# A four-block routed-expert network on 8 cores: hand-placed table loads in the routed blocks, and new held-back slots

## The chip, the cores and the metric

One Trainium2 chip, 8 of its cores, one program, no communication between the cores. The metric is device time of the slowest core in microseconds. Each engine of a core (TensorE, or PE; VectorE, DVE; ScalarE, ACT; GpSimd, POOL; SyncE, SP) works off its own list of instructions in order; semaphores join them. Waits, register and branch instructions don't count as busy.

## The reference: what is computed

64 images of 224 x 224 become 64 tokens of 64 numbers each (a two-level Haar transform, resized, times a 7 x 64 matrix). Then come four blocks; each has a mixer over the tokens of an image and a layer of experts, each added to the stream `h`:

```python
h = tok(x)
h = h + attn0(layernorm(h)); h = h + ffn0(layernorm(h))   # 8 experts, routed per image, 128 hidden
h = h + attn1(layernorm(h)); h = h + ffn1(layernorm(h))   # softmax attention; 8 experts, top 2 per token, 64 hidden
h = h + attn2(layernorm(h)); h = h + ffn2(layernorm(h))   # exp / cumulated sums; 8 experts, top 2, 256 hidden
h = h + attn3(layernorm(h)); h = h + ffn3(layernorm(h))   # 8 heads, linear; 16 experts, top 2, 128 hidden, relu
```

The experts of blocks 0, 1 and 2 use gelu, those of block 3 relu. The top-2 weights need one tanh for each group of tokens. The mixers of blocks 1 and 2 use exp.

## The kernel before, in words

**Front.** Tokens and block 0's mixer are computed on every core for all 64 images (to about 165 us of the span). Then each core keeps its own 8 images, 512 tokens, as 4 tiles of 128, in two groups (g = 0, 1) of two tiles.

**Routed blocks.** A block works its experts off in steps `(n, g, c)`: block, group, chunk of 128 hidden numbers, 8, 4, 16 and 16 chunks for blocks 0 to 3. A step has an up projection on TensorE (L1383: two fp32r products, with the high and the low part of the weights), the activation on ScalarE (`expert_act`, L1410), a down projection on TensorE (L1394, four matmuls), and on VectorE the products with the routing weights, added to `HO` or `XO` (L1435). The up projections run over three banks of PSUM, so TensorE can be up to three steps ahead of the activation. Every expert is computed for every token.

**Mixers, routing and finish.** For each block and group one thread holds the mixer, the norm, the routing and the bias product (`a0_` to `a3_` for each engine), and one the finish (`finish_dve`, `finish_pool`): statistics and scaling of the block's result, which is what the next mixer starts from. In block 1's mixer VectorE takes the maximum of the scores and subtracts it (L1695, L1696), ScalarE's Exp follows (L1679), then sums, a transpose, the product with the values, and VectorE's division and addition (L1704, L1707). In block 2's, ScalarE makes four shifted copies of the transposed tokens (L1790, L1791), TensorE the keys, VectorE clips them (L1814), and ScalarE takes Exp twice (L1796, L1797). The routing: tokens transposed (L526), split in high and low (L537 on ScalarE, L543 on VectorE), logits (L1541), `top2_first` on VectorE, Tanh on ScalarE (L1573), `top2_second` on VectorE (L477 to L483), transposed weights (L1587, copied at L1593), and a bias product (L1444, added at L1454).

**Order.** Nothing is scheduled at run time. `plan()` goes through slots t = 0, 1, 2, ...: in each it gives out at most one step and lets each thread that may go on do its next piece (an offset), in an order by kind and group, if banks of the ring (5, 6, 7) that the piece claims are free. `HELD_BACK` holds a piece back by so many slots: `(n, n, g, offset)` for mixers, `('finish', n, g, offset)`, `('step', n, g, c)`. What comes out is AT (the slot of each piece), BANKS and SLOT (of the steps). Each engine then walks the slots and issues what is its own. TensorE takes a thread's piece at the slot of its offset; the others one slot after the offset ahead:

```python
self.slots = {o: slots[o - 1] + 1 if drains and o else t for o, t in slots.items()}
```

In a slot ScalarE takes the threads first, then the step's activation, then casts of block 3's weights (`split_quarter_of_3_act`, from slot SPLIT_FROM[0] on, four of them); GpSimd subtracts for the low part of these (`split_eighth_of_3_pool`, from SPLIT_FROM[1] on, eight, each behind the cast that it needs); VectorE splits block 2's weights from SPLIT_FROM[2] on.

**Tables.** ScalarE's functions lie in tables, and a load (ACT_TABLE_LOAD) stands in the program where the next function isn't in the loaded one. The program has seven: Sigmoid, Exp and Gelu by `load_table` (L562, an activation of one column, which has no wait), Exp in block 1's mixer (L1679), Gelu at block 1's first step (L1410), Exp in block 2's mixer (L1796), Gelu at block 2's first step (L1410). Copies and casts, Tanh and Relu need no load of their own where they stand. `expert_act` waits for the down projection three steps back and for its up projection, then comes the automatic load; Exp at L1796 waits for the two banks and for the clip, then comes its load.

Of the kernel before, what the change touches and what calls it, by code (L numbers as in the profile page):

```python
# [36 lines left out]
def build(nc, a, out):  # L37
    ctx = ExitStack()
    with ctx:
# [84 lines left out]
        def w1_part(n, low, c, count=1):  # L124
# [43 lines left out]
        RING = (5, 6, 7)  # L168


        HELD_BACK = {('finish', 0, 0, 5): 1, ('finish', 0, 0, 7): 2, ('finish', 1, 1, 4): 6, ('finish', 1, 1, 7): 1,
                    ('finish', 3, 0, 1): 7, ('finish', 3, 0, 3): 1, ('finish', 3, 0, 5): 1,
                    ('finish', 3, 1, 4): 2, ('finish', 3, 1, 6): 2, ('finish', 3, 1, 8): 3,
                    ('step', 0, 0, 1): 1, ('step', 0, 0, 2): 4, ('step', 0, 1, 3): 1, ('step', 2, 0, 12): 1,
                    ('step', 2, 1, 4): 1, ('step', 3, 0, 9): 3, ('step', 3, 1, 5): 2, (0, 0, 0, 3): 4,
# [7 lines left out]


        def plan():
# [375 lines left out]
        def load_table(column, function):  # L561
            nc.scalar.activation(TABLE[:, column:column + 1], HALFPOW[:, 0:1], function)  # L562
# [205 lines left out]

        HIGH_EARLY = 0

        SPLIT_FROM = (10, 9, 2)

        FRONT_CLAIMS = {"tok": [(0, "rows", 1, 1), (1, "yt", 1, 2), (2, "z", 1, 3)],
                        "prep": [(0, "f", 1, 1), (4, "xic", 2, 6), (6, "u", 1, 8), (6, "q", 1, 99)],
# [627 lines left out]

        def expert_act(s, k):
            n, g, c = STEPS[k]
            if n == 2 and g == 0 and c == 0:
                s.wait_ge(s_b1a, 1)
            if k >= 3:
                s.wait_ge(s_down, k - 2)
            s.wait_ge(s_up, k + 1)
            nc.scalar.activation(HB[:, k % 3, :], PS[:, ZBANKS[k % 3], 0:2 * GC], GELU[n], bias=w[f"b1_{n}"][:, c:c + 1]  # L1410
                                 ).then_inc(s_hact, 1)
# [372 lines left out]
        def a2_act(s, g):  # L1784
            XPS, RT_, KK, KV, RR, DN = a2_buffers(g)
            yield 1
            bank = ring.wait_filled(s, ("x", 2, g))
            for b in range(2):
                src = PS[64 * b:64 * b + 64, bank, 0:GC]
                nc.scalar.copy(XPS[0:64, b, :], src)  # L1790
                ins = nc.scalar.copy(tile3(XPS[64:128, b, :])[:, :, 1:NT], tile3(src)[:, :, 0:NT - 1])  # L1791
            ins.then_inc(ring.drain(("x", 2, g)), 1)
            yield 3
            x = ring.wait_filled(s, ("k", 2, g))
            s.wait_ge(s_kin, g + 1)
            nc.scalar.activation(KK, KK, ACT.Exp).then_inc(s_kexp, 1)  # L1796
            nc.scalar.activation(by_row(RR), krv_bank(x)[:, :, :, 64:128], ACT.Exp, scale=-1.0).then_inc(s_rexp, 1)  # L1797
            yield 8
            copy_bank(s, ("r", 2, g), RT_)
            yield 13  # L1800
            split_tokens_act(s, 2, g)
            yield 15
            route_tanh(s, 2, g)
            yield 17
            route_copy(s, 2, g)
# [413 lines left out]
```

## Time and profile before

| what | time |
|---|---|
| median of 3 runs | 322.77 us (318.79 to 322.87) |
| the profiled execution | 320.8 us, its slowest core's span 319.0 us |
| spans of the 8 cores | 311.2 to 319.0 us |
| busy on core 1: TensorE, VectorE, ScalarE, GpSimd | 241.8, 197.6, 164.7, 90.9 us |

All rows are of core 1, the slowest. Times count from its first instruction. A row of a timeline has the start, the length, the engine, the line, the operation with what it writes and reads, the count, and in brackets how long the engine was idle ahead of it and who released it.

### The profile page before, as it was taken

The page shows a single profiled execution, that of the slowest core. Times are in us where ns is not written, and L with a number is a line of the kernel's source. Part 1 is how long each engine was busy: PE and PEld are TensorE (multiplying, and loading weights), DVE is VectorE, ACT ScalarE, POOL GpSimd, SP SyncE. Part 2 cuts the span into 40 slices and gives each one's busy share as a digit, 9 for nine tenths or more (in the row PEclk, how much of TensorE's full clock was granted, in tenths as well). Part 3 has the DMA queues.
Part 4 walks back from the last instruction along what each step waited for, and adds up shares of the span by engine and source line. Part 5 has one row for each costly group of instructions (what it writes and reads, how often), then busy time and mean ns, then how long its engine had stood idle before and what let it go on. Part 6 is the DMA issues. An engine that isn't in the chain of part 4 may idle for free.

```text
span 319.0 us, 7385 instructions; the slowest of 8 cores (311.2 to 319.0 us)
## 1 busy us (share of the span) xinstructions
PE 241.8 (76%) x2874; PEld 178.7 (56%) x2874; DVE 197.6 (62%) x600; ACT 164.7 (52%) x267; POOL 90.9 (29%) x99
## 2 busy tenths in 40 slices
PE   0365879379988967667997984686679899799793
PEld 0021416348667534333896862574369878777692
DVE  0020336539889999874725896788563745856764
ACT  1020225627777999989724743424244545445351
POOL 7000223425188863992020542001210000001010
PEclk9975899859999999978955996558556999999878
DMA  6999999910100374201222000000000000000000
GB/s 129 249 233 248 234 235 226 225 37 3 29 11 21 99 252 117 61 0 21 115 59 77 3 1 0 3 0 0 0 3 0 0 2 1 3 0 2 0 11 8
DMA packets 11538, 21.67 MB, mean 68 GB/s; under 512 B 7264, under 2 KB 8560, under 8 KB 10352
## 3 DMA queue, kind: packets, MB, share of 16 engines
q1 hardware_dynamic: 11504, 21.20, 27.2%
q8 instruction: 23, 0.38, 0.5%
q14 instruction: 11, 0.09, 0.1%
HBM read 19.75 MB, written 0.39 MB: 63 GB/s over the span
## 4 chain that ended last, share of the span: by engine, by line
PE 45%; DVE 14%; DMA 12%; issue 11%; ACT 10%; POOL 5%; SPq 0%; POOLq 0%; DVEq 0%; ACTq 0%
DMA IMAGES<-in_x 12%; PE PS L1394 10%; PE PS L1383 5%; PE PS L1127 5%; ACT XT L1106 4%; PE PS L873 3%; POOL XT L1071 2%; PE PS L494 2%; PE PS L1541 1%; PE PS L1170 1%; ACT BIG L1410 1%; DVE XS L543 1%; PE PS L1444 1%; PE PS L666 1%; PE PS L942 1%
## 5 line engine op out<-in xcount | busy, mean ns | idle before, releaser
L1394 PE MATMUL PS<-p_w,BIG 128*128 128x128 f32 x352 | 63.0, 310 | 8.1 <-ACT BIG L1410 3.3
L1394 PEld LDWEIGHTS PS<-p_w,BIG 128*128 128x128 f32 x352 | 53.6, 218 | 12.2 <-ACT BIG L1410 9.8
L1410 ACT ACTIVATE BIG<-PS,p_b 128x256 f32<-128x256 f32 x88 | 40.7, 474 | 33.4 <-PE PS L1383 32.5
L1383 PE MATMUL PS<-XS,WSPLIT 128*128 128x256 f32 x176 | 45.4, 359 | 2.1 <-DVE XS L543 2.1
L1106 ACT ACTIVATE BIG<-BIG 128x1408 f32<-128x1408 f32 (+3 forms) x22 | 34.8, 1596 | 6.9 <-DVE BIG L1071 5.9
L1106 ACT ACTIVATE XT<-XT 128x1408 f32<-128x1408 f32 (+3 forms) x22 | 34.4, 1596 | 3.1 <-DVE XT L1071 3.1
L1383 PEld LDWEIGHTS PS<-XS,WSPLIT 128*128 128x128 f32 x176 | 31.1, 229 | 5.3 <-DVE XS L543 2.2
L1071 DVE TENSOR_TENSOR BIG<-p_w,PS 128x1024 f32<-128x1024 f32 (+4 forms) x33 | 33.0, 1041 | 0.1
L1127 PE MATMUL PS<-XT,p_w 128*32 128x64 f32 (+7 forms) x512 | 22.9, 321 | 11.7 <-issue 6.7
L1071 POOL TENSOR_TENSOR XT<-p_w,WORK 128x640 f32<-128x640 f32 (+3 forms) x17 | 25.0, 1477 | 23.4 <-PE PS L1127 23.4
L873 PE MATMUL PS<-IMAGES,p_rowmap 112*32 112x448 f32 x112 | 16.8, 727 | 17.8 <-DMA IMAGES<-in_x 17.8
L1071 DVE TENSOR_TENSOR XT<-p_w,PS 128x1024 f32<-128x1024 f32 (+3 forms) x27 | 28.3, 1083 | 2.1 <-PE PS L1127 2.1
L416 POOL TENSOR_TENSOR SMALL<-MV,HALFPOW 128x2 f32<-128x2 f32 x10 | 7.0, 702 | 61.9 <-DVE MV L405 61.9
L1127 PEld LDWEIGHTS PS<-XT,p_w 128*32 128x32 f32 x512 | 13.5, 126 | 19.6 <-issue 9.1
L1127 PE MATMUL PS<-BIG,p_w 128*32 128x64 f32 (+7 forms) x512 | 20.0, 293 | 5.2 <-ACT BIG L1106 5.2
L393 POOL TENSOR_TENSOR LNS<-LNS,HALFPOW 128x8 f32<-128x8 f32 x5 | 8.7, 1733 | 48.0 <-DVE LNS L384 48.0
L1435 DVE SCALAR_TENSOR_TENSOR HO<-PS,BIG,HO 128x64 f32<-128x64 f32 x64 | 14.4, 277 | 11.0 <-PE PS L1394 10.2
L906 ACT COPY BIG<-PS 128x448 f32<-128x448 f32 x6 | 3.2, 532 | 31.3 <-PE PS L873 29.9
L1435 DVE SCALAR_TENSOR_TENSOR XO<-PS,BIG,XO 128x64 f32<-128x64 f32 x64 | 14.9, 277 | 6.4 <-PE PS L1394 6.2
L1127 PEld LDWEIGHTS PS<-BIG,p_w 128*32 128x32 f32 x512 | 12.2, 112 | 11.1 <-ACT BIG L1106 6.5
L1071 POOL TENSOR_TENSOR BIG<-p_w,WORK 128x896 f32<-128x896 f32 (+3 forms) x11 | 16.2, 1478 | 7.3 <-DVE WORK L1001 2.7
L873 PEld LDWEIGHTS PS<-IMAGES,p_rowmap 112*32 112x32 f32 x112 | 4.3, 135 | 24.3 <-issue 18.3
(253 smaller groups left out, 425.7 us busy)
## 6 DMA issues: line engine op xcount, KB each, us to landing
IMAGES<-in_x SPq DMA_DIRECT2D x7, 1568.0 KB, 22.0
p_w<-in_w SPq DMA_DIRECT2D x2, 1024.0 KB, 5.0
XT<-in_x SPq DMA_DIRECT2D x1, 1568.0 KB, 27.8
p_w<-in_w SPq DMA_DIRECT2D x2, 544.0 KB, 4.6
LNB<-XA SPq DMA_DIRECT2D x32, 32.0 KB, 9.4
p_w<-in_w SPq DMA_DIRECT2D x3, 256.0 KB, 4.3
p_w<-in_w SPq DMA_DIRECT2D x1, 512.0 KB, 4.8
p_w<-in_w SPq DMA_DIRECT2D x1, 288.0 KB, 3.7
```

The costliest lines, as they stand in the source:

```text
L393: nc.gpsimd.tensor_tensor(deviation, stat(st, 2, g, n), HALFPOW[:, 0:n], ALU.pow).then_inc(S["rstd"], 1)
L416: nc.gpsimd.tensor_tensor(stat(st, 3, g), MV[:, TJ * g:TJ * g + TJ, 1], HALFPOW[:, 0:TJ], ALU.pow).then_inc(S["rstd"], 1)
L494: ins = nc.tensor.matmul(turned[:, :, s2], XQ[q][:, 2 * s2:2 * s2 + 2, :].rearrange("p s e -> p (s e)"), w["own_of"][:, block(q, 64)], sta ...
L873: ins = nc.tensor.matmul(PS[32 * g:32 * g + 32, b, 0:448], w["rowmap"][:, c, :], images[0:112, 2 * g:2 * g + 2, c, :], start=c == 0, stop= ...
L906: copy(YS[:, u % 2], PS[:, b, 0:448].rearrange("p (i w) -> p i w", i=2)).then_inc(s_ys, 1)
L1071: return tensor_tensor(gate_half(x, half), u, c, ALU.add)
L1106: nc.scalar.activation(GATE[x % 4][:, 0:n], GATE[x % 4][:, 0:n], ACT.Sigmoid).then_inc(s_gate, 1)
L1127: ins = nc.tensor.matmul(score_half(q, half)[32 * g:32 * g + 32], w["w0"][:, k, :], gate[:, p - first + h, par], start=k == 0 and half == ...
L1383: ins = nc.tensor.matmul(PS[:, ZBANKS[k % 3], 0:2 * GC], w1_part(n, low, c), XS[:, g, :], start=low == 0, stop=low == 1)
L1394: ins = nc.tensor.matmul(PS[:, YBANKS[Y_OF[k] % 2], block(j, P)], HB[:, k % 3, block(TI * (j % 2) + j // 2, P)], down_weights(n, c), start ...
L1410: nc.scalar.activation(HB[:, k % 3, :], PS[:, ZBANKS[k % 3], 0:2 * GC], GELU[n], bias=w[f"b1_{n}"][:, c:c + 1]).then_inc(s_hact, 1)
L1435: nc.vector.scalar_tensor_tensor(out=acc, in0=PS[:, YBANKS[Y_OF[k] % 2], block(2 * j + i, D)], scalar=combine_weights(n, g)[:, j, e:e + 1] ...
```

## The change

Two calls of `load_table` are added: Gelu ahead of the first step of blocks 1 and 2, in front of all waits of that step, and Exp in block 2's mixer behind the shifted copies of group 0, in front of the waits of Exp. 27 entries of `HELD_BACK` change, and two numbers of `SPLIT_FROM`. The plan grows from 171 to 176 slots (in an empty slot nothing is issued). Worked through, the order on the engines changes so:

- ScalarE: casts of block 3's weights one slot sooner, so the first stands ahead of step (0, 0, 5) instead of behind it; block 1: the high parts of group 0's tokens ahead of group 1's Exp; block 2: the shifted copies of group 0 ahead of the activation of step (1, 1, 3) instead of behind it (that step goes from slot 47 to 48, the piece stays at 48), copies of the transposed weights two or three steps later (group 0) or sooner (group 1); block 3: group 0's Tanh ahead of step (2, 1, 15), its copied weights ahead of step (3, 0, 3) instead of behind (3, 0, 6).
- TensorE: block 1's first transpose ahead of the last down projection of block 0; group 0's logits ahead of group 1's transposed scores, step (1, 0, 0)'s up projection ahead of group 1's output product; group 1's tokens and logits each behind one more down projection; block 2's first transpose ahead of up (1, 1, 3) and down (1, 1, 1), the keys ahead of down (1, 1, 2); in blocks 2 and 3 weights, tokens and biases between other steps. Group 0's weights and bias of block 3 move from within group 1's attention to behind downs (3, 0, 0) and (3, 0, 1).
- VectorE: block 1: group 0's maximum ahead of the finish of block 0's group 1, its sums ahead of that finish's scale; group 0's scale ahead of group 1's maximum, its routing ahead of group 1's sums; the products of step (1, 0, 3) and the finish's statistics of group 0 ahead of the first half of group 1's routing; group 0's clip of block 2 ahead of the products of step (1, 1, 2). Biases of blocks 2 and 3 move with TensorE's.
- GpSimd: all eight subtractions ahead of the finish of block 0's group 0.

```diff
@@ -168,18 +168,18 @@
         RING = (5, 6, 7)
 
 
-        HELD_BACK = {('finish', 0, 0, 5): 1, ('finish', 0, 0, 7): 2, ('finish', 1, 1, 4): 6, ('finish', 1, 1, 7): 1,
-                    ('finish', 3, 0, 1): 7, ('finish', 3, 0, 3): 1, ('finish', 3, 0, 5): 1,
-                    ('finish', 3, 1, 4): 2, ('finish', 3, 1, 6): 2, ('finish', 3, 1, 8): 3,
-                    ('step', 0, 0, 1): 1, ('step', 0, 0, 2): 4, ('step', 0, 1, 3): 1, ('step', 2, 0, 12): 1,
+        HELD_BACK = {('finish', 0, 0, 5): 1, ('finish', 0, 0, 7): 2, ('finish', 0, 0, 8): 3, ('finish', 1, 0, 8): 1,
+                    ('finish', 1, 1, 3): 1, ('finish', 1, 1, 4): 5, ('finish', 2, 1, 8): 1,
+                    ('finish', 3, 0, 1): 8, ('finish', 3, 0, 5): 1, ('finish', 3, 1, 2): 4,
+                    ('finish', 3, 1, 6): 5, ('step', 0, 0, 1): 1, ('step', 0, 0, 2): 4, ('step', 0, 1, 3): 1,
+                    ('step', 0, 1, 4): 1, ('step', 2, 0, 12): 1, ('step', 2, 0, 5): 1, ('step', 2, 1, 14): 1,
                     ('step', 2, 1, 4): 1, ('step', 3, 0, 9): 3, ('step', 3, 1, 5): 2, (0, 0, 0, 3): 4,
                     (0, 0, 0, 5): 1, (0, 0, 1, 3): 4, (0, 0, 1, 4): 3, (0, 0, 1, 6): 3, (1, 1, 0, 12): 1,
-                    (1, 1, 0, 7): 2, (1, 1, 0, 8): 1, (1, 1, 1, 13): 1, (1, 1, 1, 14): 1, (1, 1, 1, 15): 1,
-                    (1, 1, 1, 2): 2, (1, 1, 1, 5): 1, (2, 2, 0, 12): 1, (2, 2, 0, 14): 3, (2, 2, 0, 15): 1,
-                    (2, 2, 0, 18): 4, (2, 2, 0, 2): 1, (2, 2, 0, 8): 9, (2, 2, 0, 9): 3, (2, 2, 1, 1): 5,
-                    (2, 2, 1, 13): 5, (2, 2, 1, 14): 1, (2, 2, 1, 15): 2, (2, 2, 1, 16): 4, (2, 2, 1, 17): 1,
-                    (2, 2, 1, 18): 2, (3, 3, 0, 12): 4, (3, 3, 0, 13): 1, (3, 3, 0, 15): 8, (3, 3, 1, 13): 3,
-                    (3, 3, 1, 3): 1, (3, 3, 1, 4): 1, (3, 3, 1, 9): 1}
+                    (1, 1, 0, 7): 2, (1, 1, 0, 8): 1, (1, 1, 1, 13): 1, (1, 1, 1, 14): 1, (1, 1, 1, 2): 2,
+                    (1, 1, 1, 5): 1, (2, 2, 0, 12): 1, (2, 2, 0, 14): 6, (2, 2, 0, 15): 3, (2, 2, 0, 18): 4,
+                    (2, 2, 0, 8): 10, (2, 2, 0, 9): 1, (2, 2, 1, 1): 5, (2, 2, 1, 12): 1, (2, 2, 1, 13): 4,
+                    (2, 2, 1, 14): 1, (2, 2, 1, 16): 4, (2, 2, 1, 17): 2, (2, 2, 1, 18): 2, (3, 3, 0, 12): 2,
+                    (3, 3, 0, 15): 8, (3, 3, 1, 13): 3, (3, 3, 1, 3): 1, (3, 3, 1, 4): 1, (3, 3, 1, 9): 1}
 
 
         def plan():
@@ -768,7 +768,7 @@
 
         HIGH_EARLY = 0
 
-        SPLIT_FROM = (10, 9, 2)
+        SPLIT_FROM = (9, 4, 2)
 
         FRONT_CLAIMS = {"tok": [(0, "rows", 1, 1), (1, "yt", 1, 2), (2, "z", 1, 3)],
                         "prep": [(0, "f", 1, 1), (4, "xic", 2, 6), (6, "u", 1, 8), (6, "q", 1, 99)],
@@ -1402,6 +1402,8 @@
 
         def expert_act(s, k):
             n, g, c = STEPS[k]
+            if n in (1, 2) and g == 0 and c == 0:
+                load_table(1, ACT.Gelu)
             if n == 2 and g == 0 and c == 0:
                 s.wait_ge(s_b1a, 1)
             if k >= 3:
@@ -1790,6 +1792,8 @@
                 nc.scalar.copy(XPS[0:64, b, :], src)
                 ins = nc.scalar.copy(tile3(XPS[64:128, b, :])[:, :, 1:NT], tile3(src)[:, :, 0:NT - 1])
             ins.then_inc(ring.drain(("x", 2, g)), 1)
+            if g == 0:
+                load_table(0, ACT.Exp)
             yield 3
             x = ring.wait_filled(s, ("k", 2, g))
             s.wait_ge(s_kin, g + 1)
```

## Rows read from the trace of the kernel before

**Rows 1.** Cores: first to last instruction, mean granted clock of TensorE.
```profile
core 1: 319.0 us, clock 0.842
```

**Rows 2.** Stretches of 5 us of core 1: length, busy us (instructions) by engine, granted clock, DMA.
```profile
190.00:195.00 5.00, 1.61 (x25) 1.10 (x29) 3.96 (x20) 2.62 (x6) 1.40 (x2) 0.91 0.00 0
195.00:200.00 5.00, 3.03 (x31) 1.88 (x31) 2.75 (x12) 1.61 (x6) 0.70 (x1) 0.50 0.00 0
240.00:245.00 5.00, 5.00 (x24) 4.78 (x24) 1.48 (x6) 1.94 (x5) 0.00 (x0) 0.50 0.00 0
265.00:270.00 5.00, 5.00 (x43) 4.36 (x43) 2.33 (x12) 2.61 (x7) 0.70 (x1) 1.00 0.01 2
300.00:305.00 5.00, 5.00 (x23) 4.48 (x21) 2.52 (x13) 1.19 (x4) 0.00 (x0) 0.50 0.00 0
```

**Rows 3.** Groups by line, ScalarE: count, busy us, mean ns, idle before and its releaser.
```profile
L1410 ACT ACT_TABLE_LOAD x2 | 2.6, 1283 | 1.9 <-PE PS L1383 1.9
...
L562 ACT ACTIVATE TABLE<-HALFPOW 128x1 f32<-128x1 f32 x3 | 0.6, 202 | 0.0
```

**Rows 4.** The chain of waits from 165 to 235 us: start, us, what.
```profile
220.04 1.28 ACT L1796
```

**Rows 5.** Timeline of ScalarE: start, us, line, operation, idle before and its releaser.
```profile
202.28 0.20 ACT L1573 ACTIVATE RV<-RV 128x2 f32<-128x2 f32 x1 [1.97 <-DVE RV L457]
203.33 1.28 ACT L1410 ACT_TABLE_LOAD   x1 [0.85 <-PE PS L1383]
204.62 1.20 ACT L1410 ACTIVATE BIG<-PS,p_b 128x256 f32<-128x256 f32 x3
...
216.67 0.47 ACT L1410 ACTIVATE BIG<-PS,p_b 128x256 f32<-128x256 f32 x1
217.16 0.26 ACT L1790 COPY XM<-PS 64x128 f32<-64x128 f32 x1
...
217.97 0.26 ACT L1791 COPY XM<-PS 64x126 f32<-64x126 f32 x1
...
220.04 1.28 ACT L1796 ACT_TABLE_LOAD   x1 [1.81 <-DVE XM L1814]
221.33 0.31 ACT L1796 ACTIVATE XM<-XM 128x128 f32<-128x128 f32 x1
...
233.84 0.20 ACT L1573 ACTIVATE RV<-RV 128x2 f32<-128x2 f32 x1 [0.37 <-DVE RV L457]
235.09 1.28 ACT L1410 ACT_TABLE_LOAD   x1 [1.05 <-PE PS L1383]
236.39 1.20 ACT L1410 ACTIVATE BIG<-PS,p_b 128x256 f32<-128x256 f32 x3
```

**Rows 6.** Timeline of VectorE and GpSimd in block 1's mixer.
```profile
193.07 0.25 DVE L1695 TENSOR_REDUCE RV<-PS 128x2 f32<-128x128 f32 x1
...
193.97 0.54 DVE L421 TENSOR_SCALAR XO<-HO,MV,SMALL 128x64 f32<-128x64 f32 x2 [0.32 <-POOL SMALL L416]
...
195.49 0.29 DVE L1704 TENSOR_TENSOR LNB<-PS,RV 128x128 f32<-128x128 f32 x1 [0.60 <-PE PS L1656]
...
196.87 0.70 POOL L416 TENSOR_TENSOR LNS<-MV,HALFPOW 128x2 f32<-128x2 f32 x1 [2.94 <-DVE MV L405]
...
197.84 0.29 DVE L1695 TENSOR_REDUCE RV<-PS 128x2 f32<-128x128 f32 x1 [1.05 <-PE PS L1639]
...
198.38 0.53 DVE L421 TENSOR_SCALAR XO<-HO,MV,LNS 128x64 f32<-128x64 f32 x2
```

**Rows 7.** Timeline of VectorE at the end of block 1.
```profile
213.22 0.86 DVE L1435 SCALAR_TENSOR_TENSOR HO<-PS,BIG,HO 128x64 f32<-128x64 f32 x4
...
214.12 0.35 DVE L401 BATCH_NORM_STATS2 BN<-HO 128x6 f32<-128x64 f32 x2
...
215.91 0.53 DVE L421 TENSOR_SCALAR XO<-HO,MV,SMALL 128x64 f32<-128x64 f32 x2
```

**Rows 8.** The chain of waits from 235 us on, block 3's attention.
```profile
282.70 0.41 PE PS L1444 x2
```

## The prediction

> **What bounds the kernel now.** I read the cores first: core 1 is the slowest, 319.0 us, and all that follows is that core [rows 1]. Its profiled execution took 320.8 us in all, 1.8 us around the span. Next the stretches of 5 us: in the routing of block 1, from 190 us, no engine is full. TensorE works 1.61 us of the first 5 us there and 3.03 of the next, and its granted clock goes from 0.91 to 0.50 (1.2 GHz); where the experts run densely it is 5.00 of 5 us, at 0.50 or 1.00 [rows 2]. So the routing is bound by a chain of small operations that hop between engines, the experts by TensorE. Last the engines' timelines in the routing. Three table loads stand behind a wait: two in front of the first Gelu of blocks 1 and 2, one in front of the first Exp of block 2's mixer; the chain of waits runs through the last one in full [rows 3 to 5].
>
> **The planner.** The change has two parts, and they meet. I worked the planner through for both tables of held-back slots; it is plain list scheduling, and all it sets is the order in which each engine is given its instructions. TensorE, VectorE, ScalarE and GpSimd each keep most of their order; what changes is in the section on the change.
>
> **Tables, first Gelu of block 1.** Now Tanh ends at 202.28 + 0.20 = 202.48, the up projection arrives at 203.33, the load follows, Gelu starts at 204.62 [rows 5]. A load without a wait starts at 202.48 and takes 1.28, and the dummy activation behind it, 0.20 long, overlaps with its neighbour by half (an estimate): 203.86, so 0.75 us sooner, if nothing else moved. But the order moves too. Block 1's normalised tokens of group 0 start at 198.38, behind the max and subtraction of group 1, which waited until 197.84 for TensorE; GpSimd had the deviation at 196.87 + 0.70 = 197.57 [rows 6]. The new order puts group 1's pair behind: 0.8 us. The order also puts group 0's pair (193.07) ahead of the finish of block 0, so that the finish's last scale moves from 193.97 to about 194.3, but the mixer's output at 195.49 no longer waits for TensorE and starts right behind, at 194.85: 0.6 us. Sum 1.4. The first up projection also passes the second group's output matmuls and comes some 0.8 sooner still (an estimate), near 201.1, when Tanh (202.48 - 1.4) has just ended. So the load by hand hides nothing there, and Gelu starts near 202.45 with or without it.
>
> **What that is worth at the end of block 1.** The next thing late is VectorE, not ScalarE. The last scaling of group 0 (0.86) and the statistics behind it (0.35, and as much again for their aggregate) now stand between the two halves of group 1's routing; the finish's normalisation comes at 215.91 [rows 7]. They move ahead of the first half, into time that the 1.4 us opened; the first half itself starts as now, since it follows group 1's logits. The finish comes 1.6 us sooner, at 214.3. Block 2's first transpose is now queued behind a step's down projection and moves ahead of it, worth 0.35: ScalarE's four shifted copies start at 215.2 instead of 217.16, 1.95 sooner.
>
> **Tables, Exp of block 2.** Here the parts collide. One more held slot in block 0 pushes the fourth step of block 1's group 1 from slot 47 to 48. The mixer of block 2, group 0, has its transposes at slot 47 in both plans, and ScalarE's piece of a thread runs one slot after the piece before: its copies, and the new Exp load behind them, are at 48. Within a slot ScalarE takes threads first, the step's Gelu after. So the order, now Gelu, copies, Exp [rows 5], becomes copies, Exp load, Gelu, Exp. The automatic loads stand where the function's table changes [rows 3, 5]; so Gelu gets a load of its own, and Exp its load again behind the wait as now. With the copies from 215.2 to 216.27: load 1.28 and 0.1 of the dummy, 217.65; load, 218.95; Gelu 0.47, 219.4; load, 220.7. Exp starts at 220.7 against 221.33: of the 1.95 only 0.6 is left. Bounds: without the gain in order Exp would come at 218.23 + 1.38 + 1.28 + 0.47 + 1.28 = 222.65, 1.3 later than now; with the hand load effective it would start when VectorE's clip is ready, about 217.8, 3.5 sooner. I take the 0.6 sooner, as it follows each row. The late Gelu delays the last step of block 1 by 2.3 us, but its sums are wanted only for group 1's mixer, some 5 us on; that mixer is 0.5 to 0.6 sooner too.
>
> After each of the loads in the rows the next activation starts within 0.02 us of the load's end (204.61 to 204.62, 221.32 to 221.33, 236.37 to 236.39) [rows 5]. The Trainium skill, page "ScalarE: Activation LUTs", section "What ACT_TABLE_LOAD costs", adds a drain to each switch that doubles it, 2.66 us in all; by it the three loads in a row would put Exp some 4.1 us later than my 220.7 (an estimate from the page), and the kernel behind where it is now. This trace does not agree: its rows show no such gap, and I go by them.
>
> **Tables, first Gelu of block 2.** Nothing in the order moves: Tanh ends at 233.84 + 0.20, a load from there ends at 235.32, Gelu at 235.45 instead of 236.39: 0.95 us, and TensorE's first down projection waits for it. With the 0.6: block 2's experts start 1.55 sooner. Bounds 0 (if the up projections came later) and 1.3.
>
> **Later blocks.** In block 2 the moved weights, tokens and biases stay within stretches where TensorE is full, at 5.00 of 5 us [rows 2]: the same work in another order, 0 with 0.3 either way. In block 3 group 0's bias product leaves the attention of group 1, where it stands on the chain for 0.41 [rows 8], and goes to where TensorE waits for VectorE anyway: 0.4 less. The casts of block 3's weights start one slot sooner, each 0.61 long, between Gelus that wait for TensorE; GpSimd's halves then follow a little sooner, ahead of two additions that have slack: 0, with 0.25 either way. GpSimd and SP are passed by nothing else, and no DMA moves. The changed banks of the ring are drained before they are claimed again.
>
> **Sum.** 0.6 + 0.95 + 0.4 = 1.95: the profiled 320.8 becomes 318.9. The four times known are 318.8, 320.8, 322.8 and 322.9, with 321.8 in the middle; 1.9 below that is my time, 319.9. A measurement can tell about 2% here, 6.4 us; this is 0.6%.
>
> **Rivals.**
> *The load by hand holds* (the step's Gelu doesn't come between, or shares the table): Exp 3.5 sooner, 3.5 + 0.95 + 0.4 = 4.85, so 317. Against it: the automatic load at 235.09 follows an Exp, with only copies and a Tanh between [rows 5].
> *The clock stays up in block 1.* TensorE's clock falls at 194, after its thin stretch; the new order makes that less thin. At 240 us 24 matmuls took 5.00 us, at 265 us 43 [rows 2], so if the 3.03 of 5 us of the stretch at 195 hold on to 213, some 10.9 us of TensorE, they would shrink by 10.9 x 19/43 = 4.8: 315.1. Against it: 195 to 200 us would still have the same few matmuls.
> *Order gives nothing.* If VectorE waits where I have it working, block 1 ends as now, Exp comes 1.3 later, and 0.95 and 0.4 just pay it back: 321.8, no change.
> *Slower: the clock falls once more in block 3.* At 300 to 305 us it is 0.50 in the midst of the experts, behind a routing of group 1 that held TensorE up [rows 2]; group 0's routing, at 271 to 275, has the same shape and stays at 1.00 now, and the new order moves a projection out of it. A step is six matmuls: 6 x 5.00/24 = 1.25 us at 0.50, 6 x 5.00/43 = 0.70 at 1.00. Each step at the lower level costs 0.55; from the fourth on the gain is gone; nine steps, 5 us: 324.9.
> *ScalarE stays busy behind a load*, for as long again as the load's own 1.28: three times 1.28 at Exp and once at block 2's Gelu, 5.1 later than forecast: 325.0. For it speaks no row; against it the 0.02 us behind three loads [rows 5]. It is what the section of the Trainium skill named above says.
>
> **Chances.** Forecast 0.56 (its own range 317.5 to 322.5); load holds 0.06; clock up 0.10; order nothing 0.10; clock down 0.16; busy behind a load 0.02. Range 314.5 to 324.8: down to the clock that stays up, up to nine slow steps. Faster beyond the bound, below 316.3, needs the clock, or the load with luck: 0.11. Slower beyond it needs two such falls: 0.05. Within: 0.84.
>
> **What would show it.** In the changed profile: nine table loads, not seven, three of them within 5 us around the fourth step of block 1's group 1, in the order Exp, Gelu, Exp; Exp about 3 us behind the clip's end; the load in front of block 2's Gelu directly behind Tanh, and the Gelu no more than 0.4 behind its up projection; max and subtraction ahead of the finish in block 1; no bias product within group 1's attention of block 3. I am wrong if Exp directly follows the clip, if the clock of 195 to 210 us reads 1.00, or if block 2's experts do not start 1 to 2 us sooner against block 1's start.

## The result and the profile after

The changed kernel takes 317.55 us (median, 316.64 to 319.63), the kernel before beside it 322.56. The ratio is 0.9885, 95% interval 0.9842 to 0.9927: 3.7 us, where 1.9 was forecast. It lies within the range. The whole interval lies below 1, but the gain is smaller than the 2% that a measurement can tell. The size is off by a factor of two, and the working misses two terms. Ratios here and below are estimated from executions in the faster of the two states in which this program runs and are not quotients of the medians, and e1, whose profiled execution fell in the slower state, has no row of marks.

The profiled execution took 319.63 us. Its slowest core:

```profile
core 1: 317.8 us, clock 0.852
```

against [rows 1] that is 1.2 us less, but the two spans can't be compared as they are: in this execution core 1 came to its first Gelu of block 0 at 176.01 us, before the change at 172.26, since its images arrived later. So from here on marks count from each core's first Gelu of block 0, in ScalarE's timeline.

The groups of ScalarE's table loads on core 1 (count, busy us, mean ns, idle before), to be held against [rows 3]:

```profile
L562 ACT ACT_TABLE_LOAD x6 | 7.7, 1283 | 0.9 <-PEq L2213 0.8
...
L1681 ACT ACT_TABLE_LOAD x1 | 1.3, 1283 | 0.0
L1412 ACT ACT_TABLE_LOAD x1 | 1.3, 1283 | 0.0
L1800 ACT ACT_TABLE_LOAD x1 | 1.3, 1283 | 0.0
```

Nine loads, not seven. Three of those at L562 are the new calls; at L1412 the two automatic loads ahead of the first Gelus are gone, and a new one stands ahead of the fourth step's Gelu; the one of block 2's Exp, now L1800, is still there. The timeline of ScalarE on core 1 shows where they stand, and answers to [rows 5]:

```profile
205.12 0.20 ACT L1575 ACTIVATE RV<-RV 128x2 f32<-128x2 f32 x1 [0.17 <-DVE RV L457]
205.34 1.28 ACT L562 ACT_TABLE_LOAD   x1
206.64 0.20 ACT L562 ACTIVATE TABLE<-HALFPOW 128x1 f32<-128x1 f32 x1
206.75 1.19 ACT L1412 ACTIVATE BIG<-PS,p_b 128x256 f32<-128x256 f32 x3
...
219.55 0.26 ACT L1792 COPY XM<-PS 64x128 f32<-64x128 f32 x1 [0.28 <-PE PS L1530]
...
220.37 0.26 ACT L1793 COPY XM<-PS 64x126 f32<-64x126 f32 x1
220.65 1.28 ACT L562 ACT_TABLE_LOAD   x1
...
222.15 1.28 ACT L1412 ACT_TABLE_LOAD   x1
223.45 0.47 ACT L1412 ACTIVATE BIG<-PS,p_b 128x256 f32<-128x256 f32 x1
223.94 1.28 ACT L1800 ACT_TABLE_LOAD   x1
225.23 0.31 ACT L1800 ACTIVATE XM<-XM 128x128 f32<-128x128 f32 x1
...
238.41 0.20 ACT L1575 ACTIVATE RV<-RV 128x2 f32<-128x2 f32 x1 [0.37 <-DVE RV L457]
238.63 1.28 ACT L562 ACT_TABLE_LOAD   x1
...
240.03 1.19 ACT L1412 ACTIVATE BIG<-PS,p_b 128x256 f32<-128x256 f32 x3
```

Three things are to be read here. The loads in front of the first Gelus now start right behind Tanh. Exp, Gelu, Exp are loaded in a row within 5 us, as forecast, and Exp starts 5.68 behind the first copy (forecast 5.5; before 4.17). And from the copies to Tanh it is 18.86 us, where [rows 5] have 16.68: whatever came sooner at the copies is lost by there. The chain of waits through that stretch (start, us, what) says where:

```profile
221.03 1.62 PE PS L1750 x4
222.64 0.85 PE PS L1394 x4
223.50 0.72 PE PS L1446 x2
224.22 1.17 PE PS L1394 x4
225.46 0.34 DVE HO L1437 x2
...
226.36 0.36 DVE BN L401 x2
226.86 0.15 DVE MV L405
227.02 0.16 DVE XM L1822
```

ScalarE's loads and the Exp at L1800 are not in it. It runs through TensorE's last products of block 1 and through VectorE, where the product of key and value (L1822) is queued behind the last scaling and its statistics, and starts only at 226.93, long after the Exp pair's end at 225.71.

The stretches of 5 us, 3.75 later than [rows 2] since the core was that much later (length, TensorE busy us and count, granted clock, DMA):

```profile
193.75:198.75 5.00, 2.42 (x36) 1.00 0.00 0
198.75:203.75 5.00, 2.76 (x24) 0.63 0.00 0
243.75:248.75 5.00, 5.00 (x40) 0.93 0.00 0
...
303.75:308.75 5.00, 4.84 (x42) 1.00 0.04 8
```

The clock still falls in block 1's routing. But where block 2's experts had 24 matmuls at 0.50, there are now 40 at 0.93, and in block 3 the stretch at 0.50 is gone.

### The profile page after: what moved, and what is told of

It reads as the page before. It is cut to its first block, busy times and chain, and to the rows that moved or that the text cites. A ratio compares the mean times of both kernels' runs of the same rounds, so it can differ in the third digit from the quotient of the medians.

```text
span 317.8 us, 7389 instructions; the slowest of 8 cores (308.3 to 317.8 us)
## 1 busy us (share of the span) xinstructions
PE 243.9 (77%) x2874; PEld 178.8 (56%) x2874; DVE 198.0 (62%) x600; ACT 167.4 (53%) x272; POOL 91.1 (29%) x99
## 4 chain that ended last, share of the span: by engine, by line
PE 41%; DVE 18%; DMA 15%; issue 10%; ACT 9%; POOL 5%; SPq 1%; POOLq 0%; DVEq 0%; ACTq 0%
DMA IMAGES<-in_x 15%; PE PS L1394 9%; PE PS L1127 6%; PE PS L1383 4%; ACT XT L1106 3%; POOL XT L1071 2%; PE PS L494 2%; PE PS L1141 2%; PE PS L942 2%; PE PS L873 2%; DVE HO L1437 1%; PE PS L1170 1%; PE PS L666 1%; DVE XS L543 1%; PE PS L1543 1%
## 5 line engine op out<-in xcount | busy, mean ns | idle before, releaser
L1394 PE MATMUL PS<-p_w,BIG 128*128 128x128 f32 x352 | 62.5, 307 | 6.3 <-ACT BIG L1412 2.3
L1394 PEld LDWEIGHTS PS<-p_w,BIG 128*128 128x128 f32 x352 | 52.7, 214 | 11.0 <-ACT BIG L1412 8.7
L1412 ACT ACTIVATE BIG<-PS,p_b 128x256 f32<-128x256 f32 x88 | 40.2, 473 | 31.2 <-PE PS L1383 30.2
L1383 PE MATMUL PS<-XS,WSPLIT 128*128 128x256 f32 x176 | 44.0, 350 | 2.2 <-DVE XS L543 2.2
L1383 PEld LDWEIGHTS PS<-XS,WSPLIT 128*128 128x128 f32 x176 | 29.9, 221 | 5.2 <-DVE XS L543 2.2
L1127 PE MATMUL PS<-BIG,p_w 128*32 128x64 f32 (+7 forms) x512 | 21.6, 305 | 5.7 <-ACT BIG L1106 5.2
L906 ACT COPY BIG<-PS 128x448 f32<-128x448 f32 x6 | 3.2, 532 | 34.2 <-PE PS L873 32.4
## 6 DMA issues: line engine op xcount, KB each, us to landing
XT<-in_x SPq DMA_DIRECT2D x1, 1568.0 KB, 30.3
```

Source lines behind the costliest of these rows:

```text
L1127: ins = nc.tensor.matmul(score_half(q, half)[32 * g:32 * g + 32], w["w0"][:, k, :], gate[:, p - first + h, par], start=k == 0 and half == ...
L1383: ins = nc.tensor.matmul(PS[:, ZBANKS[k % 3], 0:2 * GC], w1_part(n, low, c), XS[:, g, :], start=low == 0, stop=low == 1)
L1394: ins = nc.tensor.matmul(PS[:, YBANKS[Y_OF[k] % 2], block(j, P)], HB[:, k % 3, block(TI * (j % 2) + j // 2, P)], down_weights(n, c), start ...
```

## The experiments

All times stand against the kernel before on the same chip. Marks are medians over the eight cores of the profiled execution, in us from the first Gelu of block 0; a block's length is from its first activation to that of the next block, or the end (block 3's first activation is the 57th of the 88 that the steps have on ScalarE). The last column counts the cores whose granted clock falls to 0.50 within block 3 (stretches of 1 us).

| kernel | median us | ratio, 95% interval | Gelu of 1 | copies | Exp of 2 | Tanh of 2 | Gelu of 2 | block 2 | block 3 | end | falls |
|---|---|---|---|---|---|---|---|---|---|---|---|
| before | 322.56 | 1 | 32.4 | 44.9 | 50.0 | 62.5 | 65.0 | 36.9 | 44.6 | 146.3 | 5 |
| changed | 317.55 | 0.9885 (0.9842 to 0.9927) | 31.0 | 43.8 | 49.4 | 62.6 | 64.2 | 35.4 | 42.5 | 142.5 | 2 |
| e2 | 317.25 | 0.9856 (0.9799 to 0.9912) | 30.6 | 43.5 | 48.4 | 62.4 | 64.9 | 35.4 | 42.5 | 143.0 | 0 |
| e3 | 316.16 | 0.9830 (0.9777 to 0.9883) | 30.7 | 43.5 | 48.4 | 62.4 | 64.0 | 35.3 | 42.5 | 142.5 | 3 |
| e4 | 317.44 | 0.9865 (0.9812 to 0.9918) | 31.0 | 43.8 | 47.4 | 62.6 | 64.2 | 35.5 | 42.5 | 142.5 | 2 |
| e5 | 316.58 | 0.9852 (0.9814 to 0.9891) | 31.0 | 43.8 | 49.5 | 62.6 | 65.2 | 35.1 | 42.5 | 142.9 | 0 |
| e6 | 320.31 | 0.9944 (0.9907 to 0.9982) | 30.7 | 43.5 | 49.2 | 62.4 | 64.0 | 36.4 | 44.6 | 145.0 | 8 |
| e7 | 317.30 | 0.9859 (0.9815 to 0.9903) | 31.7 | 44.7 | 47.6 | 60.4 | 62.0 | 35.2 | 42.5 | 139.7 | 2 |
| e8 | 317.56 | 0.9869 (0.9822 to 0.9917) | 30.7 | 43.5 | 47.1 | 63.1 | 64.7 | 35.1 | 42.5 | 142.7 | 2 |
| e9 | 318.22 | 0.9916 (0.9880 to 0.9952) | 30.7 | 43.5 | 49.2 | 62.0 | 63.6 | 35.7 | 42.5 | 142.2 | 0 |
| e10 | 317.44 | 0.9873 (0.9824 to 0.9922) | 30.3 | 43.1 | 48.8 | 60.5 | 62.1 | 37.2 | 42.5 | 141.8 | 1 |
| e11 | 319.47 | 0.9920 (0.9886 to 0.9954) | 30.7 | 43.5 | 49.2 | 62.4 | 64.0 | 35.3 | 44.7 | 144.0 | 8 |
| e12 | 317.82 | 0.9868 (0.9817 to 0.9918) | 31.2 | 44.9 | 47.8 | 59.2 | 60.8 | 36.6 | 42.5 | 139.9 | 0 |

**e1: the loads alone**, in the kernel before, its order kept.

```diff
+            if n in (1, 2) and g == 0 and c == 0:
+                load_table(1, ACT.Gelu)
...
+            if g == 0:
+                load_table(0, ACT.Exp)
```

> The kernel before with the two load calls alone; its old order has the fourth step's Gelu of block 1's group 1 ahead of the shifted copies, so here the load of Exp is not undone. Times of places are counted from a core's first Gelu of block 0. My theory (each load is worth what it no longer adds behind its wait): Gelu of block 1 0.75 us sooner than before, Exp of block 2 another 1.3, Gelu of block 2 another 0.95; 3.0 us in all, ratio to before 0.991, seven loads in the trace. If in addition the early Gelu load in front of block 2 is what lets TensorE's clock rise about 2 us sooner there, 0.985. Rival (only the new order counts, the loads are hidden or undone): 0.998 to 1.002.

317.81 us, 0.9834 (0.9769 to 0.9898). In the old order the loads do what they say: the last step's Gelu stands ahead of the copies, nothing comes between the load of Exp and Exp, and on core 3 Exp starts at 218.58, directly behind the clip's end at 218.47.

**e2: the order alone**, the changed kernel without the three calls.

```diff
-            if n in (1, 2) and g == 0 and c == 0:
-                load_table(1, ACT.Gelu)
...
-            if g == 0:
-                load_table(0, ACT.Exp)
```

> The changed kernel without its two load calls: only the new order. My theory: seven loads, none between the fourth step's Gelu and the copies; Exp of block 2 about 0.9 us sooner than in the changed kernel (it has one load behind the clip instead of three in a row), Gelu of block 2 0.95 later against its up projection; by these two the same as the changed kernel, 0.988 to before; with the clock of block 2 rising 2 us later as before, 0.994. Rival (the loads carry the gain): 0.998 to 1.002. Rival (the order carries all, the loads only cost): 0.985 or less.

317.25 us. Either half alone can't be told apart from both together; they don't add. Block 1's Gelu stands at 30.6 without the load and at 30.7 with it on the cores that reach that place alike, so there the load indeed hides nothing.

**e3 and e4: the load of Exp left out, and moved behind the step's Gelu.** e3 drops the second call of the change; e4 moves it:

```diff
             nc.scalar.activation(HB[:, k % 3, :], PS[:, ZBANKS[k % 3], 0:2 * GC], GELU[n], bias=w[f"b1_{n}"][:, c:c + 1]
...
+            if (n, g, c) == (1, 1, 3):
+                load_table(0, ACT.Exp)
...
-            if g == 0:
-                load_table(0, ACT.Exp)
```

> The changed kernel with the Gelu loads and without the Exp load by hand. My theory: two loads fewer than the changed kernel, Exp of block 2 0.9 us sooner, and VectorE's wait for the late last step of block 1 gone as well, 0.3 to 0.6 more; 316.3 us where the changed kernel has 317.6, ratio to before 0.984. Rival (the three loads in a row lie beside other work and cost nothing): 0.9885, as the changed kernel.

> The changed kernel with its Exp load moved behind the fourth step's Gelu of block 1's group 1, so that the order is copies, Gelu, load, Exp. My theory: seven loads; the load lies beside TensorE's keys and VectorE's clip, Exp starts right behind the clip, 2.1 to 2.2 us sooner than in the changed kernel; 2.2 to 2.7 us of the time, 315.1, ratio to before 0.979. Rival (Exp is not on the path there): 0.9885. Rival (what is won at Exp is lost to TensorE's clock in block 2): 0.984 to 0.9885.

On cores that reach the copies alike, e4 brings Exp 2.1 us sooner (47.1 for 49.2) and e3 0.8. Tanh of block 2 doesn't move in either. (e3's ratio is near the 0.984 of its theory, but its interval overlaps the changed kernel's, and the end of the median core is the same 142.5.) ScalarE and VectorE of e4, core 4:

```profile
209.20 0.47 ACT L1412 ACTIVATE BIG<-PS,p_b 128x256 f32<-128x256 f32 x1
...
209.69 1.28 ACT L562 ACT_TABLE_LOAD   x1
...
211.70 0.31 ACT L1800 ACTIVATE XM<-XM 128x128 f32<-128x128 f32 x1 [0.52 <-DVE XM L1818]
...
214.01 0.86 DVE L1439 SCALAR_TENSOR_TENSOR HO<-PS,BIG,HO 128x64 f32<-128x64 f32 x4 [0.64 <-PE PS L1394]
...
215.47 0.25 DVE L1822 TENSOR_TENSOR XM<-XM,PS 128x128 f32<-128x128 f32 x1
```

One load suffices here and Exp follows the clip, yet L1822 starts 7.37 behind the first copy (208.10), to the hundredth as in the changed kernel on core 0 (210.85 to 218.22). The scaling at 214.01 waited for TensorE. So Exp is not on the path in the new order, and three loads in a row cost nothing.

**e5: without the Gelu load of block 2.**

```diff
-            if n in (1, 2) and g == 0 and c == 0:
+            if n == 1 and g == 0 and c == 0:
```

> The changed kernel without the Gelu load by hand ahead of block 2's first Gelu (block 1's and the Exp's stay). Times count from each core's first Gelu of block 0. Theory of the prediction: the automatic load follows the up projection, so that Gelu starts 0.95 later, about 65.3 where the changed kernel has 64.0 to 64.5, and everything behind it is 0.95 later: 318.5 where the changed kernel has 317.55. Rival, the clock decides in block 2: the wait of TensorE for this Gelu, some 1.1 us, also puts off the return of its clock to 1.00 (at 67 to 70 in the changed kernel) by 2 us or more, and the end comes 2 to 3 us later: 320.

Gelu comes 0.94 later, as expected of it. The end is 0.4 later, and the time is not: 0.9852 against 0.9885, intervals overlapping. The clock's return isn't put off.

**e6 and e7: the slots halved.** Both have all loads. e6 has the new slots of blocks 0 and 1 and the old ones of blocks 2 and 3, e7 the reverse (an entry of `HELD_BACK` belongs to the block that it names). With e1 (old, old) and the changed kernel (new, new) that is a square.

```diff
e6, against the changed kernel: the entries below for e11, and
-('finish', 3, 0, 1): 8, ('finish', 3, 1, 2): 4, ('finish', 3, 1, 6): 5, (3, 3, 0, 12): 2,
+('finish', 3, 0, 1): 7, ('finish', 3, 0, 3): 1, ('finish', 3, 1, 4): 2, ('finish', 3, 1, 6): 2,
+('finish', 3, 1, 8): 3, (3, 3, 0, 12): 4, (3, 3, 0, 13): 1,
e7, against the changed kernel:
-('finish', 0, 0, 8): 3, ('finish', 1, 0, 8): 1, ('finish', 1, 1, 3): 1, ('finish', 1, 1, 4): 5, ('step', 0, 1, 4): 1,
+('finish', 1, 1, 4): 6, ('finish', 1, 1, 7): 1, (1, 1, 1, 15): 1,
-        SPLIT_FROM = (9, 4, 2)
+        SPLIT_FROM = (10, 9, 2)
```

> The changed kernel with the held-back slots of blocks 2 and 3 as before the change; those of blocks 0 and 1, the loads and the weight splits as changed. Theory: the fall of TensorE's clock within block 3 (at 127 to 130 on seven of eight cores before, on two of eight after) comes from the slots of blocks 2 and 3 (group 0's bias product and weights within group 1's attention); so it is back on at least five cores, and the end comes 0.8 to 1.5 later than in the changed kernel, about 318.5; block 2's clock returns at 67 to 70 as there. Rival: block 3's fall follows from how block 2 begins; then it stays away, and the time is the changed kernel's within 0.5 us.

> The changed kernel with the held-back slots of blocks 0 and 1 and the weight splits as before the change; the slots of blocks 2 and 3 and the loads as changed. Theory: block 1 ends as in the kernel with loads only (TensorE's clock at 1.00 from 42 to 45 or longer on half the cores, Tanh of block 2 at 60.3 to 63.2), block 2's clock returns at 66 to 72, and block 3 keeps 1.00 on at least six cores, so the end is 0.8 to 1.5 sooner than with loads only: 316.5. Rival: block 3's fall is there as with loads only, 317.8.

(Before the change the clock falls in block 3 on five of eight cores; the seven in the expectation of e6 is a wrong count.) Blocks 2 and 3: in the changed kernel block 2 is 1.0 shorter than in e6 and block 3 2.1, and two cores fall in block 3 instead of eight; e7 has nearly the same two lengths. Blocks 0 and 1: against e7 the copies of the changed kernel come 0.9 sooner, and Tanh of block 2 2.2 later. With the new slots there, the ratio goes from 0.9834 to 0.9944 with the old slots behind (intervals apart), from 0.9859 to 0.9885 with the new ones (not told apart). Where they differ is TensorE's clock: on five of e7's cores it is back at 1.00 from 42 to 52, in the changed kernel on one core, from 47 to 50. First e7's core 0, then the changed kernel's, the 5 us from 45 on:

```profile
217.02:222.02 5.00, 3.19 (x18) 1.00 0.00 0
```

```profile
212.32:217.32 5.00, 4.79 (x16) 0.50 0.00 0
```

**e8: VectorE's product first.** e4, and in `blocks_dve` block 2's group 0 goes on to its reciprocal ahead of the last scaling of block 1.

```diff
+                if t - DOWN_AFTER - 1 in STEP_IN and STEP_IN[t - DOWN_AFTER - 1] == late:
+                    running[len(BLOCKS) + BLOCKS.index((2, 0))].run(t + 1)
+                    expert_scale(v, late)
...
```

> As e4 (the Exp load behind the step's Gelu), and on VectorE the product of key and value, the divisor and its reciprocal of block 2's group 0 are put ahead of the last scaling of block 1 and the statistics behind it. Theory: Exp is ready 2 us early but VectorE has two pieces queued in front of the product; with them behind, the numerator comes 1.2 us sooner (limited by the running sum, which TensorE has behind the last down projection), and Tanh of block 2 stands at 61.2 where e4 and the changed kernel have 62.4 (from the first Gelu of block 0); group 1's mixer is about 1.5 later, and hidden. Rival, TensorE at its lower clock sets the place of Tanh: it stays at 62.4. If it moves, the end moves by 0 to 1.2: 316.3 to 317.5.

A miss. The product starts 5.31 behind the first copy instead of 7.37, but the scaling and the statistics now stand between the reciprocal and the numerator, which is where it was (8.85 behind the copy, 8.84 in the changed kernel); group 1's finish, pushed back, holds up TensorE, and Tanh is 0.5 later. The two pieces have to be somewhere in that stretch.

**e9, e10 and e12: the clock by itself.** Matmuls are added whose result nobody reads, in front of waits on TensorE in the mixers (nine in block 2; thirteen in block 1 and nineteen in block 2; e12 has e7's slots, thirteen and twenty-two).

```diff
+        def fill(pe, n, count):
+            k = STEPS.index((n, 0, 0))
+            pe.wait_ge(s_hact, k - 2)
+            for _ in range(count):
+                nc.tensor.matmul(PS[:, ZBANKS[k % 3], 0:P], w["I"][:, :], w["I"][:, :], start=True, stop=True)
...
```

> The changed kernel with nine matmuls more on TensorE (128x128, identity by identity, into a bank that nothing reads until it is overwritten) in front of the waits of block 2's two mixers, where TensorE stands idle. Theory: the order of the change is worth what it is worth because of TensorE's clock, which in block 2's routing stays at 0.50 until 67 to 70 us behind the first Gelu of block 0; with the engine busier there, the clock comes back before or soon after block 2's first Gelu (64), and since the 4 to 6 us of experts at 0.50 shrink to somewhat over half, the end comes 1.5 to 2.5 sooner: 315.5. Rival: the extra matmuls only stand in front of the chain's own, up to 0.4 each where they outlast the wait; the clock returns where it did, and the end comes 0 to 1.5 later: 318.3.

> As e9 with nineteen such matmuls in block 2's mixers, and thirteen in block 1's, where the clock falls from 1.00 to 0.50 at 22 to 25 us. Theory: the clock no longer falls there, or falls later; block 1's experts (TensorE busy for some 14 us at 0.50, from 30 to 44) then end 4 to 6 us sooner, and block 2's begin at 1.00: the end 5 to 8 us sooner, 311. Rival: the fall comes all the same, the extra matmuls then take 0.40 instead of 0.20 each and put the chain back by 1 to 3 us: 319.5.

> The kernel of e7 (all loads, blocks 0 and 1 in the order of before, blocks 2 and 3 in the new one) with thirteen extra matmuls in block 1's mixers and twenty-two in block 2's, as in e10. Theory: e7's five good cores reach the end at 139.7 from the first Gelu of block 0 with the clock at 0.50 from 52 to 66; if that stretch stays at 1.00, block 2 begins some 1.5 us sooner and its first steps shrink by 1 to 2: ends at 137 to 140 on most cores, 314.5 in all. Rival: the clock falls in the last stretch of block 2's routing anyway, as in e9 and e10, and the ends stay at 139.5 to 143: 317.

In e9 the clock returns at 58 to 60 instead of 67 to 70, and falls again at 61 to 63, ahead of block 2's first steps. In e10 it falls at 28 to 33 instead of 22 to 25, returns at 46 to 52, and falls once more at 62 to 67 on six cores. Stretches of e10, core 0, whose zero is 165.26:

```profile
190.26:195.26 5.00, 3.14 (x34) 1.00 0.00 0
...
200.26:205.26 5.00, 3.90 (x16) 0.50 0.00 0
...
215.26:220.26 5.00, 4.24 (x30) 1.00 0.01 3
...
230.26:235.26 5.00, 4.86 (x25) 0.69 0.00 0
```

From the first Gelu of block 0 to 140 us on, the changed kernel's cores are at 0.50 for about 48 to 53 us, those of e10 for 21 to 42, those of e12 for 24 to 31. The end moved by 0.7 in e10, and in e12 it comes 0.2 later than in e7. Block 1's experts, still mostly at 0.50, last 12.8 from Gelu to copies with and without the extra matmuls. What they gain ahead of Tanh (2.1 in e10) is given back in block 2, whose first steps meet the lower clock (37.2 long instead of 35.4). Neither theory held: the clock can be moved, but the loss moves with it.

**e11: block 2's slots alone as before.**

```diff
-('finish', 2, 1, 8): 1, ('step', 2, 0, 5): 1, ('step', 2, 1, 14): 1, (2, 2, 0, 14): 6, (2, 2, 0, 15): 3,
-(2, 2, 0, 8): 10, (2, 2, 0, 9): 1, (2, 2, 1, 12): 1, (2, 2, 1, 13): 4, (2, 2, 1, 17): 2,
+(2, 2, 0, 14): 3, (2, 2, 0, 15): 1, (2, 2, 0, 2): 1, (2, 2, 0, 8): 9, (2, 2, 0, 9): 3,
+(2, 2, 1, 13): 5, (2, 2, 1, 15): 2, (2, 2, 1, 17): 1,
```

> The changed kernel with block 2's held-back slots alone as before the change, so that group 0's weights and bias products and group 1's token transposes stand among the first five steps of block 2 again; block 3's bias product stays out of group 1's attention. Theory: block 2's slots decide when TensorE's clock returns there: about 8 us behind block 2's first Gelu on at least five cores (3 to 5.5 in the changed kernel), block 3 then begins 36.4 behind that Gelu instead of 34.7 to 35.2, and the fall at 124 to 128 stays away on most cores, since the bias product has left the attention: the end 1.5 later than in the changed kernel, 319. Rival: the fall in block 3 goes with the late return in block 2, as in e6: it is there on at least five cores, and the time is e6's, 320.3.

The rival held: the fall in block 3 is on all eight cores, though the bias product has left the attention, and the end of the median core is 1.5 later than in the changed kernel (0.9920, an interval that overlaps the changed kernel's). Of the theory's first half the size holds, the count not quite: the clock comes back 8 us behind the Gelu on four cores, where five were expected, and on the other four after 2.5. Where it is late, this is what it looks like. TensorE at the start of block 2, first the changed kernel, then e11 (its lines are numbered eleven lower), both core 1:

```profile
238.76 1.65 PE L1383 MATMUL PS<-XS,WSPLIT 128*128 128x256 f32 x6
240.54 1.22 PE L1394 MATMUL PS<-p_w,BIG 128*128 128x128 f32 x4
...
244.12 0.42 PE L1589 MATMUL PS<-p_I,BIG 128*16 128x128 f32 x1
244.33 0.34 PE L526 MATMUL PS<-p_I,LNB 128*128 128x128 f32 x1
244.50 0.61 PE L1394 MATMUL PS<-p_w,BIG 128*128 128x128 f32 x4
```

```profile
234.21 1.65 PE L1372 MATMUL PS<-XS,WSPLIT 128*128 128x256 f32 x6
...
237.00 0.42 PE L1578 MATMUL PS<-p_I,BIG 128*16 128x128 f32 x1
...
238.63 0.79 PE L1435 MATMUL PS<-p_b,ROUTED 16*128 16x128 f32 x2
239.36 0.47 PE L515 MATMUL PS<-p_I,LNB 128*128 128x128 f32 x1
...
243.76 0.61 PE L1383 MATMUL PS<-p_w,BIG 128*128 128x128 f32 x4
```

In the changed kernel TensorE does the first three steps alone, and four matmuls of a down projection take 0.61 instead of 1.05 or 1.22 from 5.7 us behind the first up projection on. In e11 the transposed weights, the bias product and the tokens stand among these steps, each at 0.50, and the first down projection of 0.61 comes 9.6 behind.

But the order alone doesn't decide it. On cores 0 and 3 of e11 every instruction of TensorE, VectorE and ScalarE starts at the same place, within 0.02 us, from 30 us behind the first Gelu of block 0 to the first Gelu of block 2 (64.0 on both). Yet on core 0 the clock comes back at 71.6 and block 2 is 36.3 long, on core 3 at 66.6 and 34.3. TensorE in the 5 us from 67 on, core 0 and then core 3:

```profile
237.32:242.32 5.00, 5.00 (x24) 0.54 0.00 0
```

```profile
232.12:237.12 5.00, 4.77 (x41) 1.00 0.00 0
```

So the clock's return has its price apart from any order, 2 us here. And where the clock does the same, the slots change little: from block 2's first Gelu to the end it is 78.9 to 79.1 on the six cores of e6 and e11 that get it back within 2.7 us and on the changed kernel's two that do within 2.8, all of which fall once in block 3. What goes with the new slots of block 2 is a rarer late return: 7.6 us or more behind the Gelu on 18 of 24 cores with the old ones (before, e6, e11), on 2 of 56 with the new ones (changed, e2 to e5, e7, e8; both in e2).

## Why the prediction came out as it did

**Block 1's order: right, too large.** The maximum moved as worked out, and the hand load hides nothing (e2). But Gelu came 1.62 sooner on core 1, not 2.15, and the copies 1.36, not 1.95: the tokens of group 0 gained 0.9 (from 26.12 to 25.24 behind the first Gelu of block 0) where the working had 1.4.

**The three loads: right as a sequence, wrong as a term.** "Of the 1.95 only 0.6 is left" takes Exp to be what the mixer waits for. It was so before [rows 4]; in the new order it is not (e4). What failed is the step from the clip to what is late next: the working had VectorE ready at the clip and didn't carry on to the product behind it, which is queued behind the last scaling and its statistics, and these behind TensorE at 0.50. In place of 0.6 sooner, Tanh stands 0.1 later (62.5 to 62.6). The remark that the step's sums "are wanted only for group 1's mixer" missed that VectorE takes them first. The rival by which ScalarE stays busy behind a load did not come: Gelu at 223.45 and Exp at 225.23 start within 0.02 of their loads' ends, with three in a row. That rival is the switch of twice the length that the Trainium skill, page "ScalarE: Activation LUTs", section "What ACT_TABLE_LOAD costs", states; this trace doesn't agree with it.

**Block 2's Gelu: right, 0.93 for 0.95.** Tanh to Gelu is 1.62 instead of 2.55, and e5 puts 0.94 back. But only 0.4 of it arrives at the end.

**Blocks 2 and 3: the missed terms.** "0 with 0.3 either way" for block 2 is the step that failed most: the block is 1.5 shorter. The working took the stretch at 240 us, where TensorE is full at 0.50 [rows 2], and said that the same work in another order takes the same time. It does not, since with the order it changes on how many cores the clock comes back late: 2.7 to 5.0 us behind the Gelu in the changed kernel, 7.9 to 9.3 before (e6 and e11 against the changed kernel). For block 3 0.4 was forecast, and 2.1 came, most of it because only two cores fall instead of five. That the bias product gave its 0.4 isn't shown: e6 has block 3's old slots and e11 the new ones, both fall on all cores, and block 3 is 44.6 and 44.7 long. The rival had this fall coming, not going. It goes with block 2's slots (e11), not with the bias product, which did move: in the changed kernel it starts at 279.0, 10.1 ahead of the products of group 1's attention at L1918, before 5.0 ahead of them.

**The sum.** 0.8 (first Gelu of block 2) + 1.5 + 2.1 = 4.4 by the medians of the parts, 3.8 by those of the ends, 3.7 by the runs; 1.95 was forecast as 0.6 + 0.95 + 0.4. The forecast is near for a wrong reason: 0.6 of it doesn't exist, 0.4 isn't shown, and what replaced them, the clock, wasn't in the sum; that the time lies in the range is in part luck. The test that it named, block 2's experts 1 to 2 us sooner, gave 0.8 on the median core and 0.1 on core 1, whose clock had been at 1.00 from 42 to 49 before. Counted from block 1's first Gelu, which is closer to the test's words, they start 0.6 later on the median core (32.7 to 33.3). By its own measure that step missed.

**What stays open.** With one order the cores don't agree on the clock: one rises at 47 in the changed kernel and seven don't, five of e7's and none of e6's at 42. It isn't the order alone: in the changed kernel every instruction of TensorE, VectorE and ScalarE starts at the same place on cores 0 and 3, within 0.02 us, from 25 to 47, and only core 3 rises. What decides it wasn't found. Nor why all cores of e6 and e11 fall in block 3, while in the changed kernel the two that fall are those whose clock came back first behind block 2's Gelu (2.7 and 2.8 us, the others 4.2 to 5.0): the rows of TensorE in the 10 us ahead are alike in e11 and in the changed kernel. No version is measurably faster than the changed one. e7 is 2.7 ahead of it at the end of the median core, but the slowest core sets the time: three of its cores miss the higher clock, and images arrive at different times.

## What to carry to other kernels

Where a wait is removed, follow the next queue to its second and third entry, and on every engine: the load went, and the product behind it waited for two pieces of another group. Where the clock of TensorE has two levels, moving small products out of the first steps behind a thin stretch can be worth more than the waits one removes, not by less work but because fewer cores get the clock back late; read it as the length of each block per core, not as a busy share, and compare cores of one execution before an order is given the credit. A load by hand works only if no function of another table stands between it and its use; look for that in the order of the program, not in the time.

## What the runs showed of the hardware

- Time at the lower clock is no measure of loss: e12's cores are at 0.50 for 24 to 31 us, e7's for 41 to 53, and it gains nothing over e7, while a return 5 us sooner at block 2's start is worth about 2 us (34.3 for 36.3 on cores 3 and 0 of e11).
- With the same program, the cores of one execution differ by whether the clock rises or falls at a place, even where their instructions start alike within 0.02 us up to there (e11, cores 0 and 3), and so by 1.5 us in block 3 (42.5 or 44.0 in the changed kernel).
